# v1, k2 and v2 multiplied whole in float32; ad applied by DVE behind down's products; Silu's table loaded behind the last exponentials

## The chip, the cores and the metric

The kernel runs on the 8 cores of one Trainium2 chip, one batch element on each core, with no traffic between the cores. The metric is the device time of the slowest core in microseconds.

## What is computed

Each core has x (128 rows of 512), a context (128 x 512) and a mask (128 x 128), all in float32. The weights are the same for all cores.

```python
x = layernorm(x)                                   # and the unnormalised x is added once more below
h = rmsnorm(x) * ln_weight
q, k, v = h @ w_q.T, ctx @ w_k.T, ctx @ w_v.T      # 32 heads of 128
score = q @ k.T + position_bias                    # per head, masked
attn = softmax(score) @ v
x1 = x_in + layernorm(x_in) + attn @ w_out.T       # (128, 512)
z = layernorm(x1)
gate, up = (z @ Wg.T) * ag, (z @ Wu.T) * au        # 1376 wide, Wg/Wu/Wd ternary
out = x1 + ((silu(gate) * up) @ Wd.T) * ad         # ad: one factor per output column
```

## The kernel before

**Items.** The weights come in 41 items of (mostly) 1 MB: k, q, v and o of 8 groups of 4 heads, then g, u and d of the FFN in three column blocks (512, 512 and 352 wide). `SLOTS` lists the items in TensorE's order, each with the attention steps that stand ahead of it (turn, scores, turn_probs, values, turn_x, turn_hidden). The first nine are k0, v0, k1, q0, v1, q1, q2, k2, v2; the last nine g0, u0, g1, u1, g2, u2, d0, d1, d2. SyncE loads them in this order into a ring of 8 `raw` slots; the load of item i waits until item i-8 no longer needs its slot.

**Products in parts.** A parted item's weights are split into a high part, made by ACT (`make_hi`, L370, into `w_hi`), and a low part, made by DVE (`make_lo`, L521 and L525, into `w_lo`), both of a reduced format that TensorE multiplies in one pass. An item of 4 chunks takes 12 products of 512 columns (`parted_products`, L698): high by high, high by low, low by high. Items in `WHOLE` (k0, v0, k1, d2) are multiplied in plain float32 straight from `raw`: each product is two passes, each with a record of its own in the trace, and ACT and DVE make no parts. For a parted item the raw slot comes free with its last low part (`lo_ready`), for a whole one with its products (`item_done`).

**Order on ACT and DVE.** Both run fixed orders: the steps of attention and FFN in the order of `SLOTS`, and behind each step a call of `fill`, which makes as many pieces of high (ACT) or low (DVE) parts as `HI_FILL` or `LO_FILL` say. A piece is a quarter of an item in the first six items, half of one later (2 chunks) and one chunk for d.

**A group of heads.** `take_projection` copies q, k, v out of PSUM (ACT, L383); TensorE turns q and k (L846), ACT copies them (qT L392, kT L399), TensorE makes the scores (L856), DVE adds the bias that GpSimd has masked (L533) and takes the maximum (L535), ACT the exponentials (L406), DVE normalises (L539, L541), TensorE turns the probabilities (L865), ACT copies them (`take_probs`, L416), TensorE multiplies by v (`values`, L878), and ACT and DVE split the result (L424, L554) for the o item. Group 7's last steps are cut in halves: the second half of the turned probabilities is copied by ACT.

**The norm between attention and FFN.** Behind o7 DVE adds the residual (L624) and centres (L629), TensorE turns (`turn_x(1)`, L830), ACT makes the high part (L481). Just ahead of that ACT loads the table of Silu (L477).

**The end.** g and u are parted, DVE multiplies g by ag (L645), ACT takes Silu (L489), DVE multiplies by u (L654), TensorE turns (L887), ACT and DVE split (L503, L660). d0 and d1 are parted and accumulate in `DOWN`; DVE multiplies that by ad and adds it to y (L678, L680). d2 has three chunks of rows (128, 128, 96), is whole, and goes into two other banks, 384 and 128 columns wide (L812). Its weights are multiplied by ad beforehand by GpSimd, chunk by chunk (L349), when `ad` and the last load are there; DVE then only adds y (L685), and SyncE stores the two parts (L302).

## Time and profile before

| | us |
|---|---|
| median of 2 unprofiled runs (lowest, highest) | 163.02 (162.67, 163.36) |
| the profiled execution, its own time | 161.77 |
| span of its slowest core (core 6) | 160.0 |
| spans of the 8 cores | 158.6 to 160.0 |
| TensorE (PE) busy | 149.3 |
| DVE busy | 130.4 |
| ACT busy | 123.0 |
| GpSimd (POOL) busy | 22.9 |
| issue to landing of an o item's load (1 MB), median of 8 | 21.6 |

The profile is of one execution. "Busy" is the time in which an engine executes an instruction; PEld is TensorE's weight load, which overlaps its products. A PE record is longer than the distance to the next, since products are pipelined, so the distance of two starts is what one costs. An arrow `<-` names what an engine waited for. The clock is the share of TensorE's full 2.4 GHz that was granted.

### The profile page before, as it was taken

To read this page: it belongs to the slowest core of one execution; us is meant where nothing else is said; L and a number is where in the kernel's file an instruction comes from. 1 tells how busy PE (TensorE), PEld (TensorE's weight loads), DVE (VectorE), ACT (ScalarE), POOL (GpSimd) and SP (SyncE) were. 2 spreads that over 40 slices of the span, in tenths; PEclk is the share of its full clock that TensorE was granted. 3 is DMA by queue.
4 is the path that set the end of the run, shared out by engine and by line. 5 is a ranking of instruction groups with operands and counts; after the bars stand their busy time and mean duration, and the time that the engine had idled before them with its cause. 6 is when DMAs were issued, how large, how long until landed. Compare 5 with 4: busy or idle time off the path is not lost. (4 is left out here: it accounts for less than half of the span.)

```text
span 160.0 us, 2282 instructions; the slowest of 8 cores (158.6 to 160.0 us)
## 1 busy us (share of the span) xinstructions
PE 149.3 (93%) x781; PEld 121.6 (76%) x781; DVE 130.4 (82%) x155; ACT 123.0 (77%) x225; POOL 22.9 (14%) x27
## 2 busy tenths in 40 slices
PE   6989987999899999999999999999999969999893
PEld 6763964768778877988988888888897748889472
DVE  0121687789999989999989999989968979998972
ACT  5012668499898899999899999899989799966210
POOL 1023004003030003104000400430000006006300
PEclk9999999999999999999999999999999999999999
DMA  6899999999999999999999999999999999970002
GB/s 144 207 302 326 337 329 349 332 281 307 318 334 324 344 317 339 356 325 363 338 340 344 336 348 343 335 345 318 244 273 365 352 337 326 336 218 9 0 0 68
DMA packets 10635, 46.03 MB, mean 288 GB/s; under 512 B 1184, under 2 KB 1440, under 8 KB 6528
## 3 DMA queue, kind: packets, MB, share of 16 engines
q1 hardware_dynamic: 10624, 45.89, 88.2%
q8 instruction: 6, 0.10, 0.2%
q14 instruction: 5, 0.04, 0.2%
HBM read 45.62 MB, written 0.26 MB: 287 GB/s over the span
## 5 line engine op out<-in xcount | busy, mean ns | idle before, releaser
L525 DVE TENSOR_TENSOR w_lo<-raw,w_hi 128x1024 fp32r<-128x1024 f32 (+2 forms) x76 | 88.8, 1207 | 4.7 <-ACT w_hi L370 4.3
L370 ACT ACTIVATE w_hi<-raw 128x1024 fp32r<-128x1024 f32 (+2 forms) x76 | 70.9, 973 | 7.6 <-DMA raw<-in_wq 3.2
L326 POOL TENSOR_TENSOR bias<-bias,maskadd 128x512 f32<-128x512 f32 x8 | 13.4, 1677 | 80.0 <-DMA bias<-in_bias 80.0
L698 PE MATMUL bank<-w_hi,cT_hi 128*128 128x512 f32 x56 | 22.7, 406 | 0.5 <-ACT w_hi L370 0.5
L698 PE MATMUL bank<-w_hi,xT_hi 128*128 128x512 f32 (+1 forms) x56 | 22.3, 399 | 0.6 <-ACT w_hi L370 0.3
L698 PE MATMUL bank<-w_hi,cT_lo 128*128 128x512 f32 x56 | 21.9, 392 | 0.0
L698 PE MATMUL bank<-w_hi,xT_lo 128*128 128x512 f32 (+1 forms) x56 | 20.9, 382 | 0.0
L698 PE MATMUL bank<-w_lo,cT_hi 128*128 128x512 f32 x56 | 15.8, 395 | 0.7 <-DVE w_lo L521 0.7
L698 PE MATMUL bank<-w_lo,xT_hi 128*128 128x512 f32 (+1 forms) x56 | 15.6, 383 | 0.2 <-DVE w_lo L525 0.2
L698 PE MATMUL bank<-w_hi,at_hi 128*128 128x512 f32 x36 | 14.7, 408 | 0.2 <-ACT at_hi L424 0.2
L698 PE MATMUL bank<-w_lo,at_hi 128*128 128x512 f32 x36 | 13.6, 391 | 0.0
L698 PEld LDWEIGHTS bank<-w_lo,cT_hi 128*128 128x128 f32 x56 | 10.5, 188 | 3.7 <-DVE w_lo L521 1.5
L698 PEld LDWEIGHTS bank<-w_hi,xT_hi 128*128 128x128 f32 x56 | 10.5, 188 | 3.5 <-issue 1.2
L406 ACT ACTIVATE pr<-sc,negmax 128x128 f32<-128x128 f32 x32 | 12.4, 390 | 0.5 <-DVE negmax L535 0.5
L698 PEld LDWEIGHTS bank<-w_hi,cT_hi 128*128 128x128 f32 x56 | 10.5, 188 | 2.9 <-ACT w_hi L370 0.9
L698 PEld LDWEIGHTS bank<-w_lo,xT_hi 128*128 128x128 f32 x56 | 10.2, 188 | 2.5 <-DVE w_lo L525 0.8
L698 PEld LDWEIGHTS bank<-w_hi,cT_lo 128*128 128x128 f32 x56 | 10.5, 188 | 1.9
L698 PEld LDWEIGHTS bank<-w_hi,xT_lo 128*128 128x128 f32 x56 | 10.6, 188 | 1.6
L698 PE MATMUL bank<-w_hi,at_lo 128*128 128x512 f32 x36 | 10.3, 394 | 0.0
L856 PE MATMUL bank<-kT,qT 128*128 128x128 f32 x64 | 8.7, 279 | 1.3 <-ACT qT L392 0.8
L856 PEld LDWEIGHTS bank<-kT,qT 128*128 128x128 f32 x64 | 7.9, 191 | 2.0 <-ACT qT L392 1.7
L399 ACT ACTIVATE kT<-bank 128x512 f32<-128x512 f32 x8 | 4.7, 594 | 6.1 <-PE bank L784 6.1
(87 smaller groups left out, 205.0 us busy)
## 6 DMA issues: line engine op xcount, KB each, us to landing
raw<-in_wo SPq DMA_DIRECT2D x8, 1024.0 KB, 21.6
raw<-in_wq SPq DMA_DIRECT2D x6, 1024.0 KB, 21.7
raw<-in_wk SPq DMA_DIRECT2D x6, 1024.0 KB, 20.9
raw<-in_wv SPq DMA_DIRECT2D x6, 1024.0 KB, 20.4
raw<-in_wgu SPq DMA_DIRECT2D x4, 1024.0 KB, 23.0
raw<-in_wk_first SPq DMA_DIRECT2D x8, 256.0 KB, 7.2
raw<-in_wv_first SPq DMA_DIRECT2D x8, 256.0 KB, 9.2
raw<-in_wq_first SPq DMA_DIRECT2D x8, 256.0 KB, 10.4
```

What stands on the lines that cost most here:

```text
L326: pool.tensor_tensor(bm[g % BIAS][:, :, :], bm[g % BIAS][:, :, :], maskadd[:, :, :].broadcast_to([P, HG, S]), ALU.add).then_inc(bm_ready, 1)
L370: act.activation(part_of(w_hi, item, piece), part_of(raw, item, piece), ACT.Copy, scale=scale)\
L399: act.activation(kT[:, :], TURN[1][:, :], ACT.Copy).then_inc(kT_ready, 1)
L406: ins = act.activation(pr[:, h, :], sc[:, h, :], ACT.Exp, bias=negmax[:, h:h + 1], scale=1.0, accum_out=rowsum[:, h:h + 1])
L525: dve.tensor_tensor(part_of(w_lo, item, piece), part_of(raw, item, piece), part_of(w_hi, item, piece), ALU.subtract).then_inc(lo_ready, 1)
L698: return pe.matmul(dst, stationary[part][0:rows, c, :], chunk_of(ring, item, c, cols), start=first, stop=last)
L856: mm = pe.matmul(S_BANK[:, cols], qT[:, cols], kT[:, cols], start=True, stop=True)
```

## The change

Four things are changed, and the two lists of fills are written anew for them.
- v1, k2 and v2 join `WHOLE`. The wait for their raw data is `first_in` for v1 and `w_in` for k2 and v2.
- GpSimd's multiplication of d2's weights by ad is left out; DVE multiplies each of the two d2 results by ad, waits, and adds y.
- Silu's table is loaded on ACT right behind the exponentials of group 7, ahead of that place's fill.
- TensorE runs 4 products of the identity ahead of `turn_x(1)`, and `turn_hidden(2)` moves from ahead of d1 to between d1's high and low products.

`MASK_BY_DVE` is an empty range, so GpSimd still masks all 8 biases; its loop goes over the same groups in the same order. `turn` waits for q and k in two waits instead of one.

In the lists of fills, three places of ACT's order differ most from before: behind `turn_x(0)` it makes q0's four pieces instead of nine pieces; behind silu(0) six (g2, u2, d0.0, d0.1) and behind turn_hidden(0)'s copy five (d0.2, d0.3, d1.0 to d1.2), where before it made five, two behind silu(1) and d1's four behind silu(2). DVE makes u2.1, d0.0 and d0.1 behind hidden(1), d0.2 ahead of gate(2), d0.3 behind it, d1.0 and d1.1 ahead of hidden(2), and d1.2 and d1.3 behind it.

```diff
--- before.py
+++ after.py
@@ -21,6 +21,10 @@
 
 LAST = 384
 WARM_UP = 8
+
+NORM_PRODUCTS = 4
+
+MASK_BY_DVE = range(0, 0)
 
 PROBS_BY_ACT = range(0, G - 1)
 FIRST = 6
@@ -49,7 +53,7 @@
 INDEX = {item: i for i, item in enumerate(ITEMS)}
 ATTENTION = INDEX[("o", G - 1)] + 1
 
-WHOLE = {("k", 0), ("v", 0), ("k", 1), ("d", 2)}
+WHOLE = {("k", 0), ("v", 0), ("k", 1), ("v", 1), ("k", 2), ("v", 2), ("d", 2)}
 
 TURNED = {("k", 0), ("k", 1)}
 PROJECTIONS = [item for item in ITEMS if item[0] in "kqv" and item not in TURNED]
@@ -94,10 +98,10 @@
     return QUEUE.index((item, piece)) + 1
 
 
-HI_FILL = [0, 0, 0, 9, 0, 1, 4, 0, 2, 0, 2, 0, 0, 2, 1, 0, 2, 1, 0, 3, 0, 2, 3, 0, 0, 1, 3, 0, 2, 0, 3, 0, 0, 0, 3, 0, 2,
-           2, 0, 3, 1, 0, 2, 1, 1, 2, 0, 2, 0, 1, 1, 0, 0, 2, 2, 3, 4, 5, 2, 0, 0, 4, 0]
-LO_FILL = [0, 0, 6, 5, 3, 2, 2, 0, 2, 4, 0, 2, 7, 0, 2, 4, 1, 2, 6, 0, 3, 4, 2, 3, 2, 0, 1, 1, 2, 1, 3, 2, 2, 2, 1, 0, 0,
-           3, 4]
+HI_FILL = [0, 0, 0, 4, 2, 0, 4, 0, 0, 0, 0, 0, 0, 2, 2, 0, 2, 1, 0, 3, 0, 2, 2, 0, 0, 1, 2, 0, 3, 0, 2, 1, 1, 0, 3, 1, 1,
+           1, 0, 2, 2, 0, 2, 2, 0, 2, 0, 2, 0, 0, 2, 0, 0, 2, 2, 3, 3, 6, 0, 5, 1, 0, 0]
+LO_FILL = [0, 0, 2, 6, 2, 0, 0, 0, 2, 5, 0, 2, 6, 0, 2, 4, 2, 0, 7, 0, 2, 5, 2, 3, 2, 0, 1, 1, 2, 1, 2, 2, 2, 2, 3, 1, 1,
+           2, 2]
 
 
 def program(nc, x, ctxt, bias, wq_first, wk_first, wv_first, wq, wk, wv, wo, wgu, wgu_last, wd, wd_last, wd_end, ag, ad, out):
@@ -195,9 +199,8 @@
         nrm_ready = sem("nrm_ready")
         x_turned, x_whole, x_hi, x_lo = sem("x_turned"), sem("x_whole"), sem("x_hi"), sem("x_lo")
         y_ready = sem("y_ready")
-        ad_scaled = sem("ad_scaled")
         mask_ready = sem("mask_ready")
-        bm_ready = sem("bm_ready")
+        bm_ready, bm_made = sem("bm_ready"), sem("bm_made")
         turned, qT_ready, kT_ready = sem("turned"), sem("qT_ready"), sem("kT_ready")
         scores_done, masked, max_ready = sem("scores_done"), sem("masked"), sem("max_ready")
         exp_done, rinv_ready, prob_ready = sem("exp_done"), sem("rinv_ready"), sem("prob_ready")
@@ -337,16 +340,12 @@
             link(pool.tensor_tensor(small[:, 4:5], mean, small[:, 3:4], ALU.mult))
             pool.tensor_scalar(small[:, 2:3], small[:, 4:5], -1.0, 0.0, ALU.mult, ALU.add).then_inc(residual_ready, 1)
             pool.wait_ge(mask_ready, 2)
-            for g in range(G):
-                add_mask(g)
+            for before, item in SLOTS[:ATTENTION]:
+                for what, g in before:
+                    if what == "scores" and g not in MASK_BY_DVE:
+                        add_mask(g)
             pool.wait_ge(squares_ready, 1)
             rsqrt(small[:, 0:1], small[:, 6:7], 1.0 / D, EPS * D * D).then_inc(scale_ready, 1)
-            last = ITEMS[-1]
-            pool.wait_ge(ad_in, 16)
-            pool.wait_ge(w_in[INDEX[last] % RAW], loaded(INDEX[last]))
-            for c in range(chunks_of(last)):
-                weights = chunk_of(raw, last, c, range(D))
-                pool.tensor_tensor(weights, weights, ad_sb[0:rows_of(last, c), :], ALU.mult).then_inc(ad_scaled, 1)
 
         @block.scalar
         def _(act):
@@ -361,8 +360,6 @@
                     act.wait_ge(first_in[i][piece], 16)
                 else:
                     act.wait_ge(w_in[i % RAW], loaded(i))
-                if item == ITEMS[-1]:
-                    act.wait_ge(ad_scaled, piece + 1)
                 if PLACE[item] >= SPLIT:
                     act.wait_ge(item_done, done(PARTED[PLACE[item] - SPLIT]))
                 block = FB[item[1]][0] + piece if item[0] == "d" else 0
@@ -466,6 +463,8 @@
                         fill()
                     elif what == "scores":
                         exponentials(g)
+                        if g == G - 1:
+                            act.activation(warm[:, :], minus_half[:, :], ACT.Silu).then_inc(act_warm, 1)
                         fill()
                 if item in PROJECTIONS:
                     take_projection(*item)
@@ -474,7 +473,6 @@
                     take_turned_q(0) if item[0] == "q" else take_turned_k(0)
                     fill()
 
-            act.activation(warm[:, :], minus_half[:, :], ACT.Silu).then_inc(act_warm, 1)
             for half in range(2):
                 blocks = range(2 * half, 2 * half + 2)
                 act.wait_ge(x_turned, half + 2)
@@ -525,9 +523,19 @@
                     dve.tensor_tensor(part_of(w_lo, item, piece), part_of(raw, item, piece), part_of(w_hi, item, piece),
                                       ALU.subtract).then_inc(lo_ready, 1)
 
+            def add_mask(g):
+                dve.wait_ge(bias_in[g % BIAS], 16 * (g // BIAS + 1))
+                if g == 0:
+                    dve.wait_ge(mask_ready, 2)
+                dve.tensor_tensor(bm[g % BIAS][:, :, :], bm[g % BIAS][:, :, :],
+                                  maskadd[:, :, :].broadcast_to([P, HG, S]), ALU.add).then_inc(bm_made, 1)
+
             def masked_scores(g):
                 dve.wait_ge(scores_done, g + 1)
-                dve.wait_ge(bm_ready, g + 1)
+                if g in MASK_BY_DVE:
+                    dve.wait_ge(bm_made, len([b for b in range(g + 1) if b in MASK_BY_DVE]))
+                else:
+                    dve.wait_ge(bm_ready, len([b for b in range(g + 1) if b not in MASK_BY_DVE]))
                 if g >= 1:
                     dve.wait_ge(exp_done, g)
                 dve.tensor_tensor(flat(sc), S_BANK[:, :], flat(bm[g % BIAS]), ALU.add).then_inc(masked, 1)
@@ -614,6 +622,9 @@
                         take_values_rest(g)
                         fill()
                     elif what == "scores":
+                        if g in MASK_BY_DVE:
+                            add_mask(g)
+                            fill()
                         masked_scores(g)
                         fill()
                         normalise_probs(g)
@@ -682,7 +693,9 @@
             for part, (dst, span) in enumerate(LAST_DOWN):
                 cols = slice(span.start, span.stop)
                 dve.wait_ge(item_done, done(ITEMS[-1]) + part)
-                dve.tensor_tensor(result[:, cols], dst[:, 0:len(span)], y[:, cols], ALU.add).then_inc(result_ready, 1)
+                dve.tensor_tensor(result[:, cols], dst[:, 0:len(span)], ad_sb[:, cols], ALU.mult).then_inc(scaled, 1)
+                dve.wait_ge(scaled, part + 2)
+                dve.tensor_tensor(result[:, cols], result[:, cols], y[:, cols], ALU.add).then_inc(result_ready, 1)
 
         @block.tensor
         def _(pe):
@@ -718,6 +731,8 @@
                 else:
                     behind = FIRST_BEHIND if INDEX[item] < FIRST else len(chunks)
                     for c in range(chunks[0], chunks[-1] + 1 + behind):
+                        if between and c == chunks[-1] + 1:
+                            between()
                         if c in chunks:
                             wait_weights(hi_ready, c)
                             if wait_hi:
@@ -750,7 +765,9 @@
                 if item in WHOLE:
                     pe.wait_ge(ctx_in, 16)
                     for c in range(DC):
-                        if c % (DC // FIRST_LOADS) == 0:
+                        if INDEX[item] >= FIRST:
+                            pe.wait_ge(w_in[INDEX[item] % RAW], loaded(INDEX[item]))
+                        elif c % (DC // FIRST_LOADS) == 0:
                             pe.wait_ge(first_in[INDEX[item]][c * FIRST_LOADS // DC], 16)
                         mm = pe.matmul(dst, ctx_raw[:, c, :], chunk_of(raw, item, c, range(GW)), start=c == 0, stop=c == DC - 1)
                     mm.then_inc(item_done, 1)
@@ -807,8 +824,6 @@
                         for c in range(chunks_of(item)):
                             rows = rows_of(item, c)
                             pe.wait_ge(hT_made, sum(chunks_of(("d", b)) for b in range(n) if ("d", b) in WHOLE) + c + 1)
-                            if n == len(FB) - 1:
-                                pe.wait_ge(ad_scaled, c + 1)
                             mm = pe.matmul(dst[:, 0:len(cols)], hT_whole[n][0:rows, c, :], chunk_of(raw, item, c, cols),
                                            start=c == 0 and (n == 0 or n == len(FB) - 1),
                                            stop=c == chunks_of(item) - 1 and n >= len(FB) - 2)
@@ -816,7 +831,8 @@
                     return
                 waits = {"wait_hi": halves_of(hT_hi, n, 1), "wait_lo": halves_of(hT_lo, n, 1)}
                 if n < len(FB) - 1:
-                    parted_products(item, DOWN[:, :], hT[n], start=n == 0, stop=n == len(FB) - 2, **waits)
+                    parted_products(item, DOWN[:, :], hT[n], start=n == 0, stop=n == len(FB) - 2,
+                                    between=lambda: turn_hidden(2) if n == 1 else None, **waits)
                     return
                 for dst, cols in LAST_DOWN:
                     parted_products(item, dst[:, 0:len(cols)], hT[n], cols=cols, **waits)
@@ -832,7 +848,9 @@
                         mm.then_inc(x_turned, 1)
 
             def turn(g):
-                pe.wait_ge(projected, max([0] + [PROJECTIONS.index((kind, g)) + 1 for kind in "qk" if (kind, g) in ROWS]))
+                for kind in "qk":
+                    if (kind, g) in ROWS:
+                        pe.wait_ge(projected, PROJECTIONS.index((kind, g)) + 1)
                 if g == 0:
                     pe.wait_ge(x_lo, 1)
                 else:
@@ -887,12 +905,18 @@
                     mm = pe.transpose(TURN[n % 2][0:rows, c * S:(c + 1) * S], hid[n % 2][:, c * P:c * P + rows], ident[:, :])
                 mm.then_inc(hid_turned, 1)
 
+            def keep_running(products):
+
+                for _ in range(products):
+                    pe.matmul(PV_BANK[:, 0:P], ident[:, :], ident[:, :], start=True, stop=True)
+
             pe.wait_ge(pool_init, 3)
-            for _ in range(WARM_UP):
-                pe.matmul(O_BANK[:, 0:P], ident[:, :], ident[:, :], start=True, stop=True)
+            keep_running(WARM_UP)
             for before, (kind, n) in SLOTS:
                 for what, g in before:
                     if what == "turn_x":
+                        if g:
+                            keep_running(NORM_PRODUCTS)
                         turn_x(g)
                     elif what == "turn":
                         turn(g)
@@ -902,7 +926,7 @@
                         turn_probs(g)
                     elif what == "values":
                         values(g)
-                    elif what == "turn_hidden":
+                    elif what == "turn_hidden" and g < 2:
                         turn_hidden(g)
                 if kind in "qkv":
                     project(kind, n)
```

## Rows read from the trace of the kernel before

**Rows 1.** List of cores, core 5: span and mean granted clock.
```profile
core 5: 159.8 us, clock 0.979
```

**Rows 2.** Costliest groups: count, busy us, mean ns, idle time ahead and its releaser.
```profile
L525 DVE TENSOR_TENSOR w_lo<-raw,w_hi 128x1024 fp32r<-128x1024 f32 (+2 forms) x76 | 88.8, 1207 | 4.7 <-ACT w_hi L370 4.3
L370 ACT ACTIVATE w_hi<-raw 128x1024 fp32r<-128x1024 f32 (+2 forms) x76 | 70.9, 973 | 7.6 <-DMA raw<-in_wq 3.2
```

**Rows 3.** Busy time by stage: length; busy us of PE, PEld, DVE, ACT, POOL; clock; DMA share; GB/s.
```profile
41.50:126.00 84.50, 84.33 (x459) 70.98 (x457) 79.70 (x85) 78.38 (x146) 10.28 (x6) 1.00 1.00 331
```

**Rows 4.** TensorE's order of time, v0's passes: start us, duration us.
```profile
13.55 0.59 PE L755 MATMUL bank<-raw,ctx_raw 128*128 128x512 f32 x1
13.98 0.59 PE L755 MATMUL bank<-raw,ctx_raw 128*128 128x512 f32 x1
```

**Rows 5.** TensorE's order of time, from k2 to the end of v2.
```profile
36.22 0.48 PE L698 MATMUL bank<-w_hi,cT_hi 128*128 128x512 f32 x1
...
39.05 1.05 PE L878 MATMUL bank<-pt,v 128*128 128x128 f32 x8
40.61 1.13 PE L856 MATMUL bank<-kT,qT 128*128 128x128 f32 x8 [0.50 <-issue]
41.49 0.48 PE L698 MATMUL bank<-w_hi,cT_hi 128*128 128x512 f32 x1
...
44.36 0.60 PE L846 MATMUL bank<-ident,q 128*128 128x128 f32 x4
```

**Rows 6.** ACT's order of time, the high parts of q2.
```profile
30.76 2.01 ACT L370 ACTIVATE w_hi<-raw 128x1024 fp32r<-128x1024 f32 x2 [2.07 <-DMA raw<-in_wq]
```

**Rows 7.** TensorE's order of time, the low products of q4.
```profile
60.58 0.62 PE L698 MATMUL bank<-w_lo,xT_hi 128*128 128x512 f32 x2
61.37 0.73 PE L698 MATMUL bank<-w_lo,xT_hi 128*128 128x512 f32 x2 [0.17 <-DVE w_lo L525]
```

**Rows 8.** ACT's and TensorE's order of time, from group 7 to the norm.
```profile
125.68 0.77 ACT L424 ACTIVATE at_hi<-bank 128x256 fp32r<-128x256 f32 x2 [1.17 <-PE bank L878]
...
129.31 1.28 ACT L477 ACT_TABLE_LOAD   x1
130.60 0.20 ACT L477 ACTIVATE warm<-minus_half 128x1 f32<-128x1 f32 x1
130.83 0.66 ACT L481 ACTIVATE xT_hi<-bank 128x256 fp32r<-128x256 f32 x2
```
```profile
130.36 0.70 PE L830 MATMUL bank<-ident,nrm 128*128 128x128 f32 x4 [1.18 <-DVE nrm L629]
```

**Rows 9.** Core 5, TensorE's order of time, first products of g0.
```profile
131.37 0.63 PE L698 MATMUL bank<-w_lo,xT_hi 128*128 128x512 f32 x1
131.79 0.63 PE L698 MATMUL bank<-w_hi,xT_hi 128*128 128x512 f32 x1
```

**Rows 10.** Order of time of three engines at d0; then, from the waits, total, times, longest.
```profile
145.27 4.24 POOL L349 TENSOR_TENSOR raw<-raw,kT 128x512 f32<-128x512 f32 x3 [10.60 <-DMA raw<-in_wd_last]
```
```profile
146.57 4.16 DVE L521 SCALAR_TENSOR_TENSOR w_lo<-raw,x_row,w_hi 128x512 fp32r<-128x512 f32 x3
...
151.15 2.72 DVE L521 SCALAR_TENSOR_TENSOR w_lo<-raw,x_row,w_hi 128x512 fp32r<-128x512 f32 x4
```
```profile
147.07 0.40 PE L698 MATMUL bank<-w_hi,cT_hi 128*128 128x512 f32 x1
...
151.28 0.55 PE L887 MATMUL bank<-ident,bias 128*128 128x128 f32 x3
```
```profile
PE bank L698 <- DVE w_lo L521: 0.7, 2, 0.6
```

**Rows 11.** DVE's and SyncE's order of time at the end.
```profile
156.61 0.89 DVE L685 TENSOR_TENSOR sc<-bank,y 128x384 f32<-128x384 f32 x2 [0.53 <-PE bank L812]
...
157.19 0.82 SPq L302 DMA_DIRECT2D out<-sc  x2
```

**Rows 12.** SyncE's order of time, the load of o2.
```profile
41.98 0.33 SPq L278 DMA_DIRECT2D raw<-in_wo  x1
```

## The prediction

> **What bounds the kernel now.** I read five views, in this order. The list of cores comes first: the slowest core spans 160.0 us in an execution that took 161.77, so 1.77 us lie around the span (table above); core 5 stands out in it by its clock [rows 1]. All terms below are read from that core, 6, and added to 161.77; the median of the unprofiled runs, 163.02, is 1.25 above this execution, and I apply the same difference to it. Next the page's groups: DVE spends 88.8 us on the low parts and ACT 70.9 us on the high parts of the weights, the two costliest groups [rows 2]. That looks like a DVE-bound kernel. The table by stages says otherwise: from 41.5 to 126 us TensorE is busy 84.33 of 84.50 us, with DVE at 79.7, ACT at 78.4 and the transfers at a share of 1.00 [rows 3]. Four resources run nearly level, and TensorE is the one without a hole. So in this stretch whatever is added to TensorE arrives at the end in full, and work taken from DVE or ACT brings only the few tenths in which TensorE waited for it. The stretches ahead of and behind this one have holes, and the change is worth what happens to those.
>
> **v1, k2 and v2 whole, TensorE's side.** A whole item is 4 chunks of 2 passes each. Two successive passes of v0 start at 13.55 and 13.98 us, so a pass takes 0.43 us and an item 8 x 0.43 = 3.44 [rows 4]. In parts, k2 occupied TensorE from 36.22 to 39.05 (2.83) and v2 from 41.49 to 44.36 (2.87) [rows 5]. So k2 costs 0.61 more and v2 0.57 more.
> - v1: before, it ran behind q0 with a 0.45 us wait for high parts; whole, it needs only the landed chunks and ends at nearly the same moment. In any case a fraction won here dies: ACT waits 2.07 us for q2's weights to land and makes their high parts from 30.76 on, ahead of the exponentials of group 0 in its order, before and after [rows 6]. Everything of TensorE behind q2 starts from there. Term: 0.
> - k2: 36.22 + 3.44 = 39.66 for its end, 40.54 after values(0), whose eight 128-column passes take as long as those of scores(1), 0.88 us (40.61 to 41.49). scores(1) waited in the old order until 40.61 for a kT that ACT produced behind the high parts of k2 and v2. Those four pieces, 3.9 us by the group mean, are gone, kT is there long before, and the 0.61 fills the hole that was there [rows 5]. Term: 0. If the hole is not there on a core, it costs 0.61.
> - v2: nothing waits behind it on TensorE, so +0.57.
>
> **The relief of DVE and ACT.** Gone are 4 + 2 + 2 = 8 pieces on each. By the group means that is 8 x 1.21 = 9.7 us of DVE and 8 x 0.97 = 7.8 us of ACT at most (four of them are half-sized) [rows 2]. What it is worth is read from TensorE's stall: from the start of v2 until the norm there is one of note, at the third w_lo product of q4, which should start at 60.58 + 2 x 0.23 = 61.04 and starts at 61.37 [rows 7]. In the new order DVE makes q4.0 ahead of the normalisation and q4.1 first behind it, and TensorE comes later anyway. Term: -0.33. Nothing else in the middle can be won.
>
> **Silu's table loaded behind the last exponentials.** The load and its one-column Silu take 1.28 + 0.20 us at 129.31, right ahead of ACT's first copy of the turned, normalised x at 130.83 [rows 8]. The first two transposes start at 130.36 and take until about 130.75, so ACT is late by less than 0.1 on this core. Term: -0.1; up to -0.4 on a core where ACT gets there later. In the new place the 1.48 us stand ahead of g0.0, g0.1, the copy of the last turned probabilities and the first at_hi of group 7 (125.68). Who waits for those: values(7), then o7 on TensorE. ACT had 1.17 us of idle time ahead of that at_hi [rows 8], so 1.48 - 1.17 = 0.31 comes through to o7. Term: +0.3. Bounds: 0 if ACT happens to be early, 1.48 if its idle time is gone.
> The Trainium skill (ScalarE: Activation LUTs, What ACT_TABLE_LOAD costs) states about 2.66 us for a switch, as 1.28 of load and 1.38 of drain. The trace agrees with the first and shows nothing of the second: the next instruction starts 1.29 us behind the load. By the page the new place would cost 2.66 + 0.2 - 1.17 = 1.7 instead of 0.3.
>
> **Products that keep TensorE running.** Four identity products (8 passes of about 0.11) are issued between o7 and turn_x(1), where TensorE idles 1.18 us. They fit into that hole, so they cost nothing on core 6; without the hole they would cost 0.9. What they may bring shows on core 5: its clock is 0.979 in the mean [rows 1], and its first products behind the norm start 0.42 us apart instead of 0.23, at 1.2 instead of 2.4 GHz [rows 9]. Eight of them ran so, 8 x 0.2 = 1.6 us. Core 6 had none of that. Term: 0, kept for the range.
>
> **ad applied by DVE, and d0's stall.** Before, GpSimd multiplies the three chunks of d2 from 145.27 on for 4.24 us. DVE makes d0's last three low parts at the same time, and they take 4.16 us; four like them take 2.72 when GpSimd is quiet, 0.68 each [rows 10]. So DVE loses about 2.1 us, and TensorE stops twice in d0's low products. From 147.07 to turn_hidden(2) at 151.28 it needs 4.21 us for 12 products that take 12 x 0.23 = 2.76, a loss of 1.4 [rows 10]. After, the multiplications are gone, five of d0's and d1's high parts are made ahead of silu(2), and DVE makes d0.0 and d0.1 behind hidden(1) already. Walking DVE's new order with 0.68 per piece from hidden(1) at 142.7, d0.3 is ready at about 148 and hidden(2) at about 150.4; TensorE needs them at 149.6 and, with turn_hidden(2) moved in behind d1's high products, at 151.7. Both are in time by over a microsecond. The scaling of hT into three chunks by ACT (about 0.9 us) is covered by d1's four low products. Term: -1.4; bounds -0.7 (only the 0.7 that the waits name) and -1.4.
> The Trainium skill (SBUF — State Buffer, Who interferes with whom) states that a DVE operation with two inputs in SBUF and a GpSimd operation that reads SBUF exclude one another for a whole instruction. The doubled durations above agree with it.
>
> **The tail.** Each of the two last DVE operations becomes two. The pair took 0.89 us [rows 11]; four take 1.78, and the second half depends on the whole. The two stores, issued 0.41 apart from 157.19 on [rows 11], had SyncE as their bound by 0.1, so +0.8 of 0.89 comes through. Bounds 0.6 to 1.0.
>
> **Sum** against the profiled execution: v2 +0.57, stall -0.33, table +0.3 and -0.1, d0 -1.4, tail +0.8 = -0.16. That is 161.6 for it and 163.02 - 0.16 = 162.9 for the median. A change of 2%, 3.3 us, is about what a measurement of this kernel can tell from no change, and this is far inside.
>
> **Rivals.**
> - The clock rescue. The median lies 1.25 above the profiled execution; if that is because some core usually loses core 5's 1.6 us behind the norm and is then the slowest, the keeping products return it, and with the GpSimd chain gone from the end nothing absorbs it. For: one core of eight does it in this profile. Against: core 5 is not the slowest there, and its clock had also fallen between 10 and 20 us, which the change doesn't touch. Time: 162.9 - 1.6 = 161.3. Chance 20%.
> - The relief is given back. DVE's new order puts d0.2 ahead of gate(2) and four pieces ahead of hidden(2). If one of these waits for ACT or a landing, the FFN's chain through silu(2) sets the end again, and the 1.4 is not won, while v2's, the table's and the tail's costs stay: 163.02 - 0.16 + 1.4 = 164.3. For: ACT has the same five pieces ahead of turn_hidden(1)'s copy. Against: over a microsecond of room in the walk. Chance 12%.
> - Slower, by the ring. The raw slots of v1, k2 and v2 come free at TensorE's end of the item and no longer at DVE's last low part. o2's load, issued at 41.98, then goes at 44.9, 2.9 us later [rows 12], and SyncE's queue behind it too. If the transfers ran dry, all later landings would shift by that, and the time would be 162.9 + 2.9 = 165.8. Against: a load of 1 MB lands 21.6 us after its issue (median of the o items, table above), while at 331 GB/s one lands every 3.2 us [rows 3], so six are queued, and it decides only from a delay of some 15 us on. Chance 6%.
> - ACT held for longer than the load when tables are switched, by another 1.4 us, which is all on o7's path once its idle time is used up: 164.3. The row of the old load, 1.29 us to the next instruction, speaks against it [rows 8]. Chance 1%.
> - The change doesn't do what it says: whole products that start at 0.46 rather than 0.43 per pass, and no hole for k2, give 0.24 x 2 + 0.61 = +1.1: 164.0. Chance 5%.
>
> **How the numbers follow.** The forecast, 162.9, has 56%. The range holds 8 in 10: down to the clock rescue, 161.3, and up to the second rival at 164.3. Over 2% faster (under 159.8) needs the rescue and a gain in the middle stretch that the trace has no room for: 4%. Over 2% slower (above 166.3) needs the ring's full delay and a lost d0: 4%. The rest, 92%, is within 2%.
>
> **What would show it.** In the new profile: v2's products 3.4 us long with no gap behind; k2's end at about 39.7 and scores(1) still near 40.6; TensorE's waits for w_lo at d0 gone, and turn_hidden(2) inside d1; GpSimd quiet after the norm; ACT's idle time ahead of group 7's at_hi gone and o7 a little later; the last four DVE operations taking 1.8 us where two took 0.9. The prediction is wrong if TensorE shows new waits between 41 and 126 us, if its clock falls in the new kernel, or if the transfers' share there drops below 0.97.

## The result, and the profile after

| | before | changed |
|---|---|---|
| median, us (all executions) | 162.61 (30) | 161.61 (31) |
| ratio, 95% interval | | 0.9952 (0.9933 to 0.9972) |
| profiled execution, us | 161.77 | 161.57 |
| spans of the 8 cores in it | 158.6 to 160.0 | 158.6 to 159.8 |

The change makes the kernel 0.5% faster, 0.8 us (0.5 to 1.1), inside the 2% that were set as no change and with the sign of the forecast, but five times its size (-0.16). The forecast median, 162.9, stood on two executions of the old kernel with a median of 163.02; its median over 30 is 162.61, so 0.41 of the distance from 162.9 to 161.61 is that of the baseline. Executions in which a die ran at a much lower clock are left out of the ratio, and the others are called undisturbed; in the experiments the former were so many that I read stages and single cores at full clock (mean above 0.95) rather than medians.

The changed kernel, page head and two engines' share, then core 3, its slowest, in the same stages as before:

```profile
span 159.8 us, 2251 instructions; the slowest of 8 cores (158.6 to 159.8 us)
PE 151.7 (95%) x777; PEld 122.8 (77%) x777; DVE 120.5 (75%) x149; ACT 117.1 (73%) x217; POOL 16.9 (11%) x24
L523 DVE TENSOR_TENSOR w_lo<-raw,w_hi 128x1024 fp32r<-128x1024 f32 (+2 forms) x68 | 78.5, 1196 | 8.5 <-ACT w_hi L367 8.0
```
```profile
core 3: us, PE busy (x) PEld busy (x) DVE busy (x) ACT busy (x) POOL busy (x), PEclk, DMA share, GB/s
41.50:126.00 84.50, 83.51 (x447) 69.39 (x445) 77.83 (x82) 78.71 (x146) 9.13 (x6) 1.00 1.01 329
```

DVE is 10 us less busy than before, and in the middle none of that shows as time: there TensorE is busy 83.5 of 84.5 us, where it was busy 84.3 [rows 3]. TensorE's order of time on core 3, start and duration, from k2 on:

```profile
35.44 3.60 PE L772 MATMUL bank<-raw,ctx_raw 128*128 128x512 f32 x8
38.87 1.05 PE L896 MATMUL bank<-pt,v 128*128 128x128 f32 x8
39.76 1.06 PE L874 MATMUL bank<-kT,qT 128*128 128x128 f32 x8
40.66 3.60 PE L772 MATMUL bank<-raw,ctx_raw 128*128 128x512 f32 x8
44.09 0.60 PE L864 MATMUL bank<-ident,q 128*128 128x128 f32 x4
...
59.65 0.50 PE L711 MATMUL bank<-w_hi,xT_hi 128*128 128x512 f32 x1 [0.99 <-ACT q L380]
...
126.67 0.71 PE L896 MATMUL bank<-pt,v 128*128 128x128 f32 x4 [0.49 <-ACT pt L413]
127.14 0.48 PE L711 MATMUL bank<-w_hi,at_hi 128*128 128x512 f32 x1
```

k2 takes 38.87 - 35.44 = 3.43 us and v2 44.09 - 40.66 = 3.43. scores(1) follows values(0) with no hole, where before it waited [rows 5]. At 59.65 there is a wait that the old kernel did not have; the old one at q4's low products [rows 7] is gone. Five of the eight cores have the new wait, 0.20 to 0.99 us of it. The second half of values(7) waits 0.49 for ACT's copy of the turned probabilities, on all eight cores (0.49 to 0.50). Why, ACT's order shows, with the table load in its new place:

```profile
122.96 1.28 ACT L467 ACT_TABLE_LOAD   x1
124.25 0.20 ACT L467 ACTIVATE warm<-minus_half 128x1 f32<-128x1 f32 x1
124.36 1.99 ACT L367 ACTIVATE w_hi<-raw 128x1024 fp32r<-128x1024 f32 x2
126.26 0.36 ACT L413 ACTIVATE pt<-bank 128x256 f32<-128x256 f32 x1
```

TensorE around d0, and DVE's last operations:

```profile
148.02 0.40 PE L711 MATMUL bank<-w_hi,cT_hi 128*128 128x512 f32 x1
...
149.88 1.07 PE L711 MATMUL bank<-w_lo,cT_hi 128*128 128x512 f32 x4
152.61 0.49 PE L905 MATMUL bank<-ident,bias 128*128 128x128 f32 x3
...
153.88 2.77 PE L827 MATMUL bank<-raw,bias 128*128 128x384 f32 x12
```
```profile
156.08 0.56 DVE L696 TENSOR_TENSOR sc<-bank,kT 128x384 f32<-128x384 f32 x1 [0.53 <-PE bank L827]
156.67 0.56 DVE L698 TENSOR_TENSOR sc<-sc,y 128x384 f32<-128x384 f32 x1
157.15 0.28 DVE L696 TENSOR_TENSOR sc<-bank,kT 128x128 f32<-128x128 f32 x1
157.47 0.29 DVE L698 TENSOR_TENSOR sc<-sc,y 128x128 f32<-128x128 f32 x1
```

No product waits for a low part between d0 and d2, which takes 153.88 - 148.02 = 5.86 us, and the four last operations end 1.68 us behind the start of the first where two ended after 0.89 [rows 11].

One core is one draw: in both kernels the cores differ by over a microsecond in when their weights land. So the same distances, between the starts of the same products of TensorE, on all 8 cores of the profiled execution (median, and range):

| stage | before | changed |
|---|---|---|
| start to scores(1) | 40.22 (39.66-40.73) | 39.70 (39.06-40.33) |
| scores(1) to turn(2): v2 | 3.74 | 4.33 |
| turn(2) to turn(3) | 17.68 (17.33-18.34) | 17.86 (17.43-18.87) |
| turn(3) to values(7) | 62.49 (62.47-63.06) | 62.47 (62.46-62.52) |
| values(7) to o7 | 1.33 | 1.68 |
| o7 to g0: the norm | 5.19 (5.15-5.78) | 5.18 (5.17-5.21) |
| g0 to d0 | 15.72 (15.71-17.32) | 15.71 (15.70-15.73) |
| d0 to d2 | 7.27 (6.08-7.41) | 5.86 |
| d2 to the end | 5.48 (5.30-5.66) | 6.01 (5.89-6.12) |

The ranges are the news. In the stages from turn(3) to d2, every one in which some cores of before were 0.6 to 1.6 us late has the same length on all cores of the changed kernel. From the start to scores(1) and from turn(2) to turn(3) the ranges got a little wider. In the undisturbed timed executions the mean of the cores' spans went from 159.73 (9 executions, taken with the experiments) to 159.14 (29), by 0.6, and the slowest core from 160.80 to 159.87, by 0.9. Nine executions of the changed kernel taken beside those nine have 159.23 and 159.83, so 0.5 and 1.0. The metric takes the slowest, so a third to a half of the gain is spread.

### The profile page after: what moved, and what is told of

It is laid out like the page before. It is cut to its first block, busy times and chain, and to the rows that moved or that the text cites. A ratio compares the mean times of both kernels' runs of the same rounds, so it can differ in the third digit from the quotient of the medians.

```text
span 159.8 us, 2251 instructions; the slowest of 8 cores (158.6 to 159.8 us)
## 1 busy us (share of the span) xinstructions
PE 151.7 (95%) x777; PEld 122.8 (77%) x777; DVE 120.5 (75%) x149; ACT 117.1 (73%) x217; POOL 16.9 (11%) x24
## 4 chain that ended last, share of the span: by engine, by line
PE 54%; DMA 23%; SPq 8%; ACT 6%; issue 4%; DVE 3%; ACTq 0%; DVEq 0%
PE bank L711 42%; DMA raw<-in_wq 16%; SPq L274 8%; DMA raw<-in_wq_first 7%; PE bank L896 3%; PE bank L864 3%; PE bank L874 2%; ACT w_hi L367 2%; ACT pr L403 2%; PE bank L883 1%; PE bank L827 1%; DVE w_lo L523 1%; PE bank L905 1%; DVE sc L698 1%; DVE sc L696 0%
## 5 line engine op out<-in xcount | busy, mean ns | idle before, releaser
L523 DVE TENSOR_TENSOR w_lo<-raw,w_hi 128x1024 fp32r<-128x1024 f32 (+2 forms) x68 | 78.5, 1196 | 8.5 <-ACT w_hi L367 8.0
L367 ACT ACTIVATE w_hi<-raw 128x1024 fp32r<-128x1024 f32 (+2 forms) x68 | 64.1, 985 | 7.7 <-DMA raw<-in_wq_first 3.4
L711 PE MATMUL bank<-w_hi,cT_hi 128*128 128x512 f32 x44 | 17.7, 403 | 0.0
L711 PE MATMUL bank<-w_hi,cT_lo 128*128 128x512 f32 x44 | 17.2, 392 | 0.0
L772 PE MATMUL bank<-raw,ctx_raw 128*128 128x512 f32 x32 | 14.5, 594 | 0.0
L711 PE MATMUL bank<-w_lo,cT_hi 128*128 128x512 f32 x44 | 11.9, 392 | 0.0
L562 DVE TENSOR_TENSOR at_lo<-bank,at_hi 128x512 fp32r<-128x512 f32 (+1 forms) x9 | 5.6, 629 | 7.5 <-ACT at_hi L421 7.5
L772 PEld LDWEIGHTS bank<-raw,ctx_raw 128*128 128x128 f32 x32 | 5.8, 190 | 5.9 <-issue 4.9
L896 PEld LDWEIGHTS bank<-pt,v 128*128 128x128 f32 x64 | 8.1, 191 | 2.0 <-ACT pt L413 1.0
L711 PEld LDWEIGHTS bank<-w_lo,cT_hi 128*128 128x128 f32 x44 | 8.2, 188 | 2.0 <-DVE w_lo L523 0.2
```

Source lines behind the costliest of these rows:

```text
L367: act.activation(part_of(w_hi, item, piece), part_of(raw, item, piece), ACT.Copy, scale=scale)\
L523: dve.tensor_tensor(part_of(w_lo, item, piece), part_of(raw, item, piece), part_of(w_hi, item, piece), ALU.subtract).then_inc(lo_ready, 1)
L562: dve.tensor_tensor(flat(at[g % 2][1], heads), columns(source, heads), flat(at[g % 2][0], heads), ALU.subtract).then_inc(at_lo, 1)
L711: return pe.matmul(dst, stationary[part][0:rows, c, :], chunk_of(ring, item, c, cols), start=first, stop=last)
L772: mm = pe.matmul(dst, ctx_raw[:, c, :], chunk_of(raw, item, c, range(GW)), start=c == 0, stop=c == DC - 1)
L896: mm = pe.matmul(dst[:, cols], proj_sb["v"][g % 2][:, cols], pt[:, cols], start=True, stop=True)
```

## The experiments

**The changed kernel again**, for comparison with what ran beside it.

> The changed kernel itself, so that the variants below have it on the same chip. Both theories: 0.4 to 0.6% faster than before (ratio 0.9952 so far).

Ratio 0.9974 (0.9919 to 1.0028), with nine undisturbed executions of before out of 31; the changed kernel's nine have a median of 161.59, as in the first measurement. Stages as in the table, with a start to scores(1) of 40.09 instead of 39.70: one profile's median in that row is good to a few tenths only.

The cores' clocks in these runs show what the two profiles above don't. Of the cores at full clock 67 of 184 had a mean clock below 0.992 in the kernel before, and 7 of 88 in the changed one. In the profiles a core with 0.986 to 0.990 had fallen to 1.2 GHz for one stretch of some products, and before's core 5 with 0.979 in two places. In the nine undisturbed executions of before, the 24 cores of this kind span 160.29 us in the mean and the other 48 span 159.46, and in six of the nine such a core was the slowest. The two halves of the change that bear on it are parted below.

**v1, k2 and v2 in parts again.**

```diff
-WHOLE = {("k", 0), ("v", 0), ("k", 1), ("v", 1), ("k", 2), ("v", 2), ("d", 2)}
+WHOLE = {("k", 0), ("v", 0), ("k", 1), ("d", 2)}
 (and HI_FILL, LO_FILL of before)
```

> The changed kernel with v1, k2 and v2 in parts again and the old lists of fills. Theory (the whole products cost TensorE time, and what is won comes from ad alone): 0.6 us less from the scores of group 1 to the turn of group 2, about 0.35 less from there to the turn of group 3, d0 without a stall all the same, so 0.5 to 0.9 us faster than the changed kernel, ratio to before about 0.991. Rival (the relief of DVE and ACT is what removes d0's stall): the stall of 1.4 us is back, and the ratio is 1.00 or above.

v2's stage is 3.74 us again (0.59 less) and d0 to d2 stays 5.86 without a stall, as the theory has it. But turn(2) to turn(3) takes 17.81 us against 17.79, not 0.35 less, so the relief of DVE and ACT cost and brought nothing there, and the mean span in the profile is 159.16 against 159.36, 0.2 less and not 0.5 to 0.9. And the metric went the other way: its two undisturbed executions took 162.89 and 163.04, over a microsecond more than the changed kernel's, with the cores of an execution spread twice as far (standard deviation 0.87 us against 0.37). The profile shows what happens to a late core. Core 6, span 160.9, in TensorE's order:

```profile
47.62 0.50 PE L711 MATMUL bank<-w_hi,at_hi 128*128 128x512 f32 x1 [0.86 <-DVE w_lo L523]
...
65.53 0.50 PE L711 MATMUL bank<-w_hi,at_hi 128*128 128x512 f32 x1 [0.35 <-DVE w_lo L523]
```

It began late, and DVE, which has no room in this kernel, fell behind it at o0 and o1. Core 2 shows one way of beginning late, a fall of the clock ahead of scores(1):

```profile
26.29 0.66 PE L864 MATMUL bank<-ident,q 128*128 128x128 f32 x4 [0.75 <-ACT q L380]
27.78 1.64 PE L874 MATMUL bank<-kT,qT 128*128 128x128 f32 x8 [0.83 <-ACT qT L389]
...
30.07 0.63 PE L711 MATMUL bank<-w_hi,xT_hi 128*128 128x512 f32 x1
30.50 0.63 PE L711 MATMUL bank<-w_hi,xT_lo 128*128 128x512 f32 x1
```

TensorE idled 0.75 and 0.83 us around four transposes and then goes on at 0.43 us per product, 1.2 GHz. Of the 24 cores at full clock in all profiles with these items in parts, 5 fell between 25 and 36 us and reached scores(1) at 41.0 to 41.7 us; of the 78 with them whole, 3 did (40.9 to 41.4). The mean of all of them is 40.55 in parts and 40.06 whole, so what v2 costs behind scores(1) has been won ahead of it. The start of values(7) is at 124.78 us in the mean of the 24 and at 124.90 in the mean of the 78, with standard deviations of 0.91 and 0.50; without the run of q4's later high parts below, which is late on every core, the 70 others have 124.80, 0.40 and a maximum of 125.7 against 126.7. Neither of my theories had this: whole products leave the mean as it is and hold the late cores. The ratio to before is 1.0019 (0.9868 to 1.017) from two undisturbed executions, so the size is open.

**ad by GpSimd again.**

```diff
+            for c in range(chunks_of(last)):
+                weights = chunk_of(raw, last, c, range(D))
+                pool.tensor_tensor(weights, weights, ad_sb[0:rows_of(last, c), :], ALU.mult).then_inc(ad_scaled, 1)
...
-                dve.tensor_tensor(result[:, cols], dst[:, 0:len(span)], ad_sb[:, cols], ALU.mult).then_inc(scaled, 1)
-                dve.wait_ge(scaled, part + 2)
-                dve.tensor_tensor(result[:, cols], result[:, cols], y[:, cols], ALU.add).then_inc(result_ready, 1)
+                dve.tensor_tensor(result[:, cols], dst[:, 0:len(span)], y[:, cols], ALU.add).then_inc(result_ready, 1)
```

> The changed kernel with ad multiplied into d2's weights by GpSimd again and a single DVE operation on each result. Theory (GpSimd slows DVE): DVE's pieces beside GpSimd's 4.2 us take 1.2 to 1.8 us instead of 0.7, TensorE stops 0.8 to 1.5 us between d0 and d2, the tail is 0.55 shorter: 0.3 to 0.9 us slower than the changed kernel. Rival (the new fills alone remove the stall): no stop, only the shorter tail, 0.5 us faster than the changed kernel.

d0 to d2 takes 6.31 to 7.33 us (median 6.74, +0.9), the end 5.37 (-0.6); ratio 0.9982 (0.9948 to 1.0016), its undisturbed median 162.12 against 161.59. Core 3, GpSimd's, DVE's and TensorE's order of time:

```profile
144.68 4.71 POOL L355 TENSOR_TENSOR raw<-raw,kT 128x512 f32<-128x512 f32 x3 [9.22 <-DMA raw<-in_wd_last]
```
```profile
144.77 3.48 DVE L526 SCALAR_TENSOR_TENSOR w_lo<-raw,x_row,w_hi 128x512 fp32r<-128x512 f32 x2
...
151.56 1.40 DVE L526 SCALAR_TENSOR_TENSOR w_lo<-raw,x_row,w_hi 128x512 fp32r<-128x512 f32 x2
```
```profile
148.91 0.51 PE L716 MATMUL bank<-w_hi,cT_lo 128*128 128x512 f32 x1 [0.67 <-DVE cT_lo L678]
```

Two of d's low parts take 3.48 us beside GpSimd and two like them 1.40 without it. The theory holds: with GpSimd's multiplication in place the new fills and the later turn_hidden(2) do not remove the stop.

**Silu's table at the old place.**

```diff
-                        if g == G - 1:
-                            act.activation(warm[:, :], minus_half[:, :], ACT.Silu).then_inc(act_warm, 1)
...
+            act.activation(warm[:, :], minus_half[:, :], ACT.Silu).then_inc(act_warm, 1)
             for half in range(2):
```

> The changed kernel with Silu's table loaded where it was, behind the fill of values(7). Theory: values(7) to o7 takes 1.34 us instead of 1.68, o7 to g0 stays 5.2 on most cores: up to 0.3 us faster, ratio to before about 0.993. Rival (the load ahead of the norm delays some core's xT_hi by 0.2 to 0.6 us, and the slowest core feels it): no difference, or slower.

values(7) to o7 is 1.34 again on seven cores, as the theory has it, and 1.93 on core 1; and the norm takes 5.15 to 6.22 us. Core 1, the latest, ACT and then TensorE:

```profile
130.07 1.06 ACT L367 ACTIVATE w_hi<-raw 128x1024 fp32r<-128x1024 f32 x1 [0.68 <-DMA raw<-in_wgu]
131.15 1.28 ACT L474 ACT_TABLE_LOAD   x1
```
```profile
133.06 0.47 PE L710 MATMUL bank<-w_hi,xT_hi 128*128 128x512 f32 x1 [1.32 <-ACT xT_hi L478]
```

ACT waited for g1's weights to land, the load stood behind that, and the norm behind the load. Mean spans 159.38 and 159.36, undisturbed medians 161.79 and 161.59, ratio 0.9966 (0.9905 to 1.0027): 0.34 us is won on seven of eight cores and up to 1.0 lost on some. The rival is nearer.

**No keeping products.** `NORM_PRODUCTS = 0`.

> The changed kernel without the four products ahead of turn_x(1). Theory (they cost nothing and bring nothing that a median shows): the same time as the changed kernel within 0.2 us, and the clock of all cores 0.985 or more in nearly all runs. Rival (the clock rescue): in a good part of the runs a core falls to 1.2 GHz behind the norm, has a mean clock of 0.98 to 0.99 and spans 0.8 to 1.6 us more, so the median is 0.5 us or more above the changed kernel's.

All stages are those of the changed kernel (norm 5.20, g0 to d0 15.72), one undisturbed execution took 161.77, and 4 of 40 cores had a mean clock below 0.992, against 7 of 88. With the table in its new place, nothing shows that they bring anything.

**Both undone:** no keeping products, and Silu's table at the old place.

> The changed kernel with both of its changes at the norm undone: Silu's table loaded at the old place, no keeping products. Theory (each of the two guards the clock, since the runs without one of them showed no fall behind the norm): with both gone some cores go from g0 to d0 in 17.2 to 18.6 us instead of 15.7, the mean clock of more than a tenth of the cores is below 0.992, and the slowest core is 0.3 to 1.0 us later than the changed kernel's. Rival (the falls behind the norm belong to the parted v1, k2 and v2): every core takes 15.7 us, and the time is that of the run with the table alone at its old place, within 0.3 us.

This is the largest effect of the study. Its list of cores:

```profile
core 0: 160.5 us, clock 0.989
core 1: 161.3 us, clock 0.989
...
core 5: 158.4 us, clock 0.998
core 6: 161.0 us, clock 0.989
```

TensorE at the norm on core 0, then on core 5:

```profile
130.09 0.70 PE L845 MATMUL bank<-ident,nrm 128*128 128x128 f32 x4 [1.18 <-DVE nrm L639]
131.45 0.77 PE L710 MATMUL bank<-w_hi,xT_hi 128*128 128x512 f32 x1 [0.66 <-ACT xT_hi L478]
132.01 0.63 PE L710 MATMUL bank<-w_lo,xT_hi 128*128 128x512 f32 x1
132.44 0.63 PE L710 MATMUL bank<-w_hi,xT_hi 128*128 128x512 f32 x1
```
```profile
129.89 0.70 PE L845 MATMUL bank<-ident,nrm 128*128 128x128 f32 x4 [1.18 <-DVE nrm L639]
130.89 0.47 PE L710 MATMUL bank<-w_hi,xT_hi 128*128 128x512 f32 x1 [0.30 <-ACT xT_hi L478]
131.20 0.40 PE L710 MATMUL bank<-w_lo,xT_hi 128*128 128x512 f32 x1
131.43 0.39 PE L710 MATMUL bank<-w_hi,xT_hi 128*128 128x512 f32 x1
```

Core 0 stood idle 1.18 and then 0.66 us and goes on at 0.43 us per product, 1.2 GHz; core 5 stood idle 1.18 and 0.30 and goes on at 0.23, 2.4 GHz. Four of the eight cores fell (g0 to d0 17.3 us). The three undisturbed executions took 163.12, 164.27 and 164.53, some 2.5 us more than the changed kernel. In these runs each change at the norm guards the clock there by itself; without either it falls on the cores whose ACT is late. Over all profiles, 12 cores without keeping products took 5.38 us or more from o7 to g0, and 9 of them fell; of the 24 that took less none did. With keeping products none of 66 fell, four with 5.5 to 6.2 us among them.

**The norm's two changes alone, on the kernel before.**

> The kernel before with the two changes at the norm alone (table behind the last exponentials, four keeping products). Theory (they cost 0.34 us before o7 and prevent the late cores and the falls behind the norm): o7 to g0 is 5.2 on all cores and g0 to d0 15.7 on all, mean of the cores within 0.3 us of before, the slowest core 0 to 0.5 us earlier; the stall of d0 remains (7.3 us from d0 to d2). Rival (they do nothing for the slowest core): 0.3 us slower than before.

The norm takes 5.20 and g0 to d0 15.71 on all four cores at full clock, as the theory has it, with values(7) to o7 at 1.67 and d0 to d2 at 5.86 to 7.86. Its one undisturbed execution took 163.41 beside 163.58 of before. That can't tell the two apart. The clocks can: two of the four cores fell between 25 and 36 us, ahead of scores(1), where this run changes nothing. Counted over the timed executions, a mean clock below 0.992 had these of the cores at full clock:

| | v1, k2, v2 in parts | whole |
|---|---|---|
| norm as before | 114 of 310 (the kernel before) | 12 of 40 (both undone), 14 of 40 (whole products and new fills alone, below) |
| norm changed | 9 of 32 (this run), 12 of 44 (in parts again) | 7 of 88 (the changed kernel) |

Either half of the change alone leaves most of the falls, and the two together leave few. The runs were taken on three chips, but the kernel before has much the same share beside each (36, 39 and 36%).

**ad by DVE alone, on the kernel before.**

> The kernel before with ad applied by DVE and GpSimd's multiplication left out, nothing else. Theory: d0 to d2 falls from 7.3 to about 5.9 us, the tail grows by 0.55: 0.85 us faster than before, ratio 0.995, all that the whole change brings. Rival (the new fills are needed too): d0 to d2 stays above 6.6 us and the ratio is 0.998 or more.

d0 to d2 is 5.86 on all four cores at full clock, so nothing else of the change is needed for it. But the time was 164.12 in the one undisturbed execution (163.03 and 163.06 of before beside it), and these cores span 159.1 to 162.0. Two of them fell behind the norm (g0 to d0 17.2 and 18.6 us). In the kernel before such a fall was partly free: its core 5 lost 1.6 us there and 1.2 less than the median core between d0 and d2 (6.08 against 7.27), as I read it since both waited for the same chain of GpSimd and DVE. With that chain gone the fall arrives at the end in full. My expectation of 0.85 us was of a core, not of the slowest one.

**turn_hidden(2) ahead of d1 again.**

> The changed kernel with turn_hidden(2) ahead of d1 again. Theory: TensorE reaches it about 0.2 us before hidden(2) is there, so d0 to d2 takes 5.9 to 6.3 us, 0 to 0.4 us slower than the changed kernel. Rival (the place of turn_hidden(2) is what won d0 to d2): 0.8 us or more slower.

d0 to d2 takes 6.31 instead of 5.86, and the one undisturbed execution took 162.31. TensorE on core 4:

```profile
150.37 0.55 PE L905 MATMUL bank<-ident,bias 128*128 128x128 f32 x3 [0.24 <-DVE bias L665]
```

0.45 us on each of the 6 cores at full clock, just above the theory's 0.4. The row gives 0.24 of it as idle time, as a PE record reaches beyond the start of the next. The later place makes up for the new fills and no more: ad by DVE alone, with the old fills and the turn ahead of d1, has 5.86 as well.

**The whole products and the new fills alone.**

> v1, k2 and v2 whole with the new lists of fills and nothing else of the change: GpSimd multiplies by ad, the table at the old place, no keeping products, turn_hidden(2) ahead of d1. Theory (whole products cost the mean core about 0.6 to 0.9 us and take the low parts' stalls off the unlucky cores): d0 to d2 6.3 to 7.3 us, mean of the cores 0.2 to 0.6 us above the changed kernel's, the spread of the cores within a run below the 0.62 us of before. Rival (whole products gain by themselves): mean of the cores 0.3 us or more below before.

Worse than either side expected: 165.67 to 167.54 in three undisturbed executions, d0 to d2 7.80 us at best. TensorE on core 0:

```profile
151.81 0.55 PE L911 MATMUL bank<-ident,bias 128*128 128x128 f32 x3 [1.73 <-DVE bias L671]
```

The new fills put six pieces of d0 and d1 ahead of hidden(2) on DVE, where it had four before. With GpSimd slowing them and turn_hidden(2) still ahead of d1, TensorE waits 1.73 us for it. On core 4 it waited 2.29 us there and went on at 0.43 us per product, so that d0 to d2 took 9.94 us. Two cores fell behind the norm too. The new fills are bad with both of these left as they were.

**q4's high parts behind the copy of q3.** The new wait at 59.65 stands behind ACT, which makes v3.1, q4.0 and q4.1 ahead of the exponentials.

```diff
 HI_FILL: values1 3 -> 1, take q3 2 -> 4     LO_FILL: masked2 2 -> 1, norm2 6 -> 7
```

> The changed kernel with q4's high parts made behind ACT's copy of q3 instead of ahead of the exponentials of group 2, and q4.0's low part behind normalise(2). Theory (the copies of ACT wait behind a piece whose weights have not landed): the waits of TensorE of 0.2 to 1.0 us near 59 us are gone, the turn of group 2 to that of group 3 takes 17.6 us instead of 18.1, 0.2 to 0.5 us faster than the changed kernel. Rival (q4's landing itself is what TensorE waits for): the wait moves to q4's high parts and the time stays.

Both miss. On core 0 the wait has moved to q4's own high part, as the rival has it, and there is one more behind it:

```profile
59.80 0.47 PE L709 MATMUL bank<-w_hi,xT_hi 128*128 128x512 f32 x1 [0.74 <-ACT w_hi L365]
...
65.46 0.50 PE L709 MATMUL bank<-w_hi,at_hi 128*128 128x512 f32 x1 [0.39 <-DVE w_lo L521]
```

turn(2) to turn(3) takes 18.15 us, turn(3) to values(7) 63.15 instead of 62.47, and the mean span is 160.15, so the time doesn't stay; the ratio to before is 0.9977 (0.9915 to 1.0038) from three undisturbed executions. Nor is it q4's landing: on the six cores with this wait ACT starts q4's high parts right behind its copy of q3 (the copy starts at 58.13, the first piece at 58.61 on core 0) and waits for no load. ACT idles 1.29 us ahead of the exponentials of group 2 instead, on every core. The change's order was the better one.

**One of g0's pieces moved behind group 7's at_hi.**

```diff
 HI_FILL: exp7 2 -> 1, values7 3 -> 4     LO_FILL: pt7 2 -> 1, at_lo7 1, xT_lo 2 -> 3
```

> The changed kernel with only one of g0's two pieces between the table load and the copy of the last turned probabilities, the other behind group 7's at_hi, on ACT and DVE. Theory (1.48 us of load against 1.17 of idle time): TensorE's wait for the turned probabilities (0.5) is gone, values(7) to o7 takes 1.34 us or less instead of 1.68, o7 to g0 stays at 5.2: 0.3 us faster than the changed kernel. Rival (ACT's fourth piece ahead of the norm ends too late): o7 to g0 grows by as much or more, no gain.

On core 6, ACT:

```profile
122.54 1.28 ACT L465 ACT_TABLE_LOAD   x1
...
124.90 0.36 ACT L411 ACTIVATE pt<-bank 128x256 f32<-128x256 f32 x1
125.85 0.77 ACT L419 ACTIVATE at_hi<-bank 128x256 fp32r<-128x256 f32 x2 [0.59 <-PE bank L894]
126.52 3.89 ACT L365 ACTIVATE w_hi<-raw 128x1024 fp32r<-128x1024 f32 x4
131.04 0.66 ACT L477 ACTIVATE xT_hi<-bank 128x256 fp32r<-128x256 f32 x2 [0.63 <-PE bank L844]
```

values(7) to o7 is back at 1.34, the norm stays at 5.18, all other stages are the changed kernel's, and the cores span 158.5 to 159.0 (mean 158.72 against 159.05 and 159.36 of the changed kernel's two profiles). ACT even keeps 0.63 us of idle time ahead of the norm. By its stages it beats both kernels, by 0.34 us over the changed one; four undisturbed executions, 160.84 to 161.85, give no ratio that would show it.

## Why the prediction was right, and where its steps missed

The forecast had the sign, and the time lies in the range. But 161.61 lies next to the 161.3 of its first rival, and not to 162.9, and the stages that make up the sum are right only in part. That they nearly add up to the difference of the two slowest cores is partly luck: the new kernel's core 3 reached scores(1) 0.85 us earlier than before's core 6 and took 0.86 more from turn(2) to turn(3), and the sum has neither.

- **What bounds**: right in that DVE and ACT lost 10 and 6 us of work and the mean time of the middle stretch did not fall with them. But "whatever is added to TensorE arrives at the end in full" is not borne out: values(7) starts at 124.78 us with the three items in parts and, but for the run of q4's later parts, at 124.80 with them whole.
- **v1, 0**: the stretch from the start to scores(1) is 0.49 us shorter in the mean with the items whole (40.55 and 40.06), in part by the rarer falls of the clock there. The prediction had no term for it. This offsets v2's cost.
- **v2, +0.57**: 0.59 (3.74 to 4.33). **k2, 0**: turn(1) to scores(1) is 4.76 us against 4.75 on core 3 and core 6 (35.00 to 39.76, 35.86 to 40.61), so the hole took the 0.61, as reasoned.
- **The relief, -0.33**: missed. Turn(2) to turn(3) became 0.2 us longer in the median, with up to 0.99 us of a wait that my walk did not have, for ACT's copy of q3 behind v3.1's and q4's pieces. I had named the place of DVE's gain and left out what ACT's new fill put ahead of the same item. Behind that stand the landings: the wait is 0.62 to 0.99 us on the three cores whose ACT had waited 1.04 to 1.53 us for v3's weights, and 0.20 or nothing on the five where that was 0.32 to 0.78. In nine profiles with the items whole, the 22 cores that reached scores(1) before 39.8 us took 18.34 from turn(2) to turn(3) in the mean, and the 16 after 40.4 took 17.56. By the prediction's own signs, new waits of TensorE between 41 and 126 us would show it wrong; these are such waits. A fall of the clock in the new kernel was another sign, and 7 of 88 cores have one. "Nothing else in the middle can be won" missed too: in before some cores took up to 63.06 us from turn(3) to values(7), in the changed kernel none over 62.52.
- **Silu's table, +0.3 and -0.1**: the first part is 0.34, on a path other than the prediction's. It let the load eat up ACT's 1.17 us of idle time ahead of at_hi. ACT still waits 0.53 us for TensorE ahead of the second at_hi on every core, and the delay comes through the copy of the last turned probabilities, for which values(7) waits 0.49. That 1.48 - 1.17 fits so well is luck. The second is 0 in the median and 0.6 on before's core 4, up to 1.0 in the run with the load at the old place: the bound of 0.4 was too narrow, since I read it from one core and ACT's waits for landings differ from core to core.
- **Keeping products, 0**: as a term of one core right, and nothing shows when they alone are taken out. The error is that I priced the norm's two changes one by one. With both undone the clock falls and the time is some 2.5 us longer. The rival of the clock rescue, which had 20%, had the right mechanism: in the kernel before, a core whose clock had fallen was the slowest in six of nine undisturbed executions. It had the wrong means (the products alone) and only one of the places: the other is ahead of scores(1), where the falls are rarer with the whole products. An estimate of its size: leave the cores with a mean clock below 0.992 out of the nine executions of either kernel, and the slowest of the others differ by 0.4 us instead of 1.0.
- **d0's stall, -1.4**: -1.41 in the medians (7.27 to 5.86), and shown from three sides: with ad by DVE alone it is gone, with ad by GpSimd again it is back, and with the items in parts again it stays away. In the walk hidden(2) is there 7.7 us behind the start of hidden(1); on core 3 it is 7.65 (143.49 to 151.14), and TensorE turns it 1.5 us later. Without the turn's new place there would be no such room: undone, it costs 0.45.
- **The tail, +0.8**: 0.53, below the stated bounds of 0.6 to 1.0. The last DVE operation does end 0.78 us later behind d2's start (3.88 against 3.10); the stores then landed in less (1.9 and 1.6 us on core 3 against 2.1 and 2.0 on before's core 6), which no run here explains.
- **Rivals**: the ring never ran dry (o2's load was issued at 44.29 instead of 41.98, and the transfers' share stayed 1.01 in the middle). The relief was not given back at d0.

The sum by stages for core 3 against before's core 6 is -0.2, close to the forecast. What it left out is that the metric is the slowest of eight: 0.3 to 0.5 of the 0.9 to 1.0 us by which the slowest core improved lie in the spread. In the count of falls both the norm and the whole products have a part. How the microseconds divide between them is open, as there were too few undisturbed executions of the two kernels that would part them.

## What to carry to other kernels

Where the metric is the slowest of many cores, read every stage, and the clock, on all of them and over many executions: a stage whose median is right can hold the gain in its range, and a single profile showed one fallen core of eight where more than one in three falls. Changes at one idle stretch have to be priced together: here either of two kept the clock up, and without both it fell. And taking a chain away exposes what was waiting behind the same chain: ad on DVE alone removed 1.4 us of stall, and its one undisturbed execution was no faster.

## What the runs showed of the hardware

- TensorE's clock fell to half on a core that had idled 1.18 and 0.66 us around four transposes, and stayed up on one that had idled 1.18 and 0.30. From g0 to d0 this cost 1.5 to 1.6 us on eight of the nine cores that fell there, and 2.9 on the ninth. Ahead of scores(1) it fell on a core that had idled 0.75 and 0.83 us around four transposes.
- DVE's low parts took 1.74 us each (3.48 for two) beside a GpSimd multiplication of two SBUF operands, against 0.70 without. The Trainium skill (SBUF — State Buffer, Who interferes with whom) has this pair of operations exclude each other; the trace agrees that they hinder each other, while the records of both engines' operations still overlap in time.
- Loading Silu's table took 1.28 us at both places, with the next instruction 1.29 us behind its start, in every profile.
